# Two constants of the list scheduler's TensorE duration estimate, in a CG-attention kernel on eight cores

**Profiler page.** The page is one execution under the profiler, slowest core; times in us unless marked ns, Lnnn a source line. Parts: engine busy times, 40 slices in busy tenths (PEclk is TensorE's granted clock), DMA queues, the critical chain, the costliest instruction groups (busy, mean ns, idle before and its releaser), DMA issues.

```text
span 12313.1 us, 169855 instructions; the slowest of 8 cores (12287.8 to 12313.1 us)
## 1 busy us (share of the span) xinstructions
PE 6321.2 (51%) x53936; PEld 2423.8 (20%) x53936; DVE 7894.9 (64%) x12917; ACT 3465.3 (28%) x3730; POOL 1015.1 (8%) x484
## 2 busy tenths in 40 slices
PE   0144555555555555555555455555555555555555
PEld 0012222122221222122221222212222122212222
DVE  3047775577756777477764777567775677747775
ACT  0012332133321333213331233213332133322332
POOL 0000110011100111001110011001110011100110
PEclk9985555655555555655556555565556555565555
DMA  2010000100010000100001000100001000010000
GB/s 80 21 33 6 1 1 29 27 1 1 1 40 16 1 1 1 50 6 1 1 7 47 2 1 1 35 21 1 1 1 47 9 1 1 1 50 4 1 1 25
DMA packets 173484, 177.89 MB, mean 14 GB/s; under 512 B 94470, under 2 KB 102859, under 8 KB 172608
## 3 DMA queue, kind: packets, MB, share of 16 engines
q1 hardware_dynamic: 172608, 167.04, 4.6%
HBM read 139.46 MB, written 27.26 MB: 14 GB/s over the span
## 4 chain that ended last, share of the span: by engine, by line
DVE 35%; PE 25%; issue 17%; ACT 14%; DMA 7%; DVEq 1%; ACTq 0%; SPq 0%
PE pq L399 18%; ACT stg L462 8%; DVE q1b L414 7%; DVE landb L414 5%; PE pq L403 5%; DVE ptl L414 5%; ACT abcs L466 4%; DVE sqbf L414 3%; DVE rst L414 3%; DVE bsn L427 2%; DVE sqbf L427 2%; PE pq L410 2%; DVE khsc L419 2%; DMA out<-sqbf 1%; DVEq L59 1%
## 5 line engine op out<-in xcount | busy, mean ns | idle before, releaser
L466 ACT CAST abcs<-pq 128x1024 bf16<-128x1024 f32 x960 | 971.5, 1012 | 3635.0 <-DVE q1b L414 3476.6
L470 POOL TENSOR_TENSOR xst<-xst,q1b 128x1024 bf16<-128x1024 bf16 x480 | 1014.9, 2114 | 11200.7 <-DVE q1b L414 11200.7
L414 DVE TENSOR_TENSOR ptl<-abcs,pq 128x1024 bf16<-128x1024 bf16 x480 | 586.4, 1222 | 1595.3 <-PE pq L403 1553.5
L462 ACT ACTIVATE stg<-stg 4x1024 f32<-4x1024 f32 (+1 forms) x992 | 1045.3, 1054 | 1264.5 <-DMA stg<-x 656.0
L399 PE MATMUL pq<-sqbf,indl 128*4 128x512 bf16 x960 | 484.3, 606 | 1438.4 <-DVE sqbf L414 1438.4
L399 PE MATMUL pq<-landb,eloc 4*128 4x512 bf16 x1920 | 966.4, 603 | 483.1 <-DVE landb L414 483.1
L399 PE MATMUL pq<-q1b,indl 128*4 128x512 bf16 x1024 | 518.8, 605 | 890.7 <-DVE q1b L414 890.7
L462 ACT ACTIVATE stg<-pq 4x1024 f32<-4x1024 f32 x480 | 485.9, 1012 | 1444.2 <-PE pq L399 1443.3
L399 PE MATMUL pq<-epsrow,ones 1*4 1x512 bf16 x1024 | 516.2, 602 | 657.1 <-ACT stg L462 627.7
L414 DVE TENSOR_TENSOR ptl<-abcs,pst 128x1024 bf16<-128x1024 bf16 x480 | 752.3, 1567 | 51.2 <-ACT abcs L466 19.0
L462 ACT ACTIVATE stg<-land 4x1024 f32<-4x1024 f32 x480 | 506.7, 1056 | 684.1 <-DVE landb L414 684.1
(11 more groups left out here) (130 smaller groups left out, 8058.5 us busy)
## 6 DMA issues: line engine op xcount, KB each, us to landing
wmt<-WQKVT_BF SPq DMA_DIRECT2D x192, 256.0 KB, 2.6
stg<-x SPq DMA_DIRECT2D x32, 512.0 KB, 3.4
wrhs<-WO_BF SPq DMA_DIRECT2D x64, 256.0 KB, 2.6
stg<-x SPq DMA_DIRECT2D x64, 256.0 KB
wrhs<-WEFF_BF SPq DMA_DIRECT2D x64, 256.0 KB, 2.6
out<-sqbf SPq DMA_DIRECT2D x64, 256.0 KB
WQKVT_BF<-stg SPq DMA_DIRECT2D x24, 256.0 KB
stg<-Wq SPq DMA_DIRECT2D x8, 512.0 KB
```

The costliest lines, as they stand in the source:

```text
L414: return K.op("v", lambda e: e.tensor_tensor(out=out, in0=a, in1=b, op=op), reads, writes, out=out)
L462: return K.op("s", lambda e: e.activation(out=out, in_=in_, func=f, **kw), tuple(reads) + (CONSTS,), writes, out=out)
L466: return K.op("s", lambda e: e.copy(out=out, in_=in_), reads, writes, out=out)
L470: return K.op("p", lambda e: e.tensor_tensor(out=out, in0=a, in1=b, op=op), reads, writes, out=out)
```

**Timings so far.**

- median of 3 runs: 12308.1 us (12303.41 to 12311.03)
- profiled execution: 12314.67 us, its span 12313.1 us
- VectorE (DVE) busy: 7894.9 us, 64%
- TensorE (PE) busy: 6321.2 us, 51%
- ScalarE (ACT) busy: 3465.3 us, 28%
- GpSimd (POOL) busy: 1015.1 us, 8%
- chain that ended last: DVE 35%, PE 25%, issue 17%, ACT 14%, DMA 7%
- granted TensorE clock, slowest core: 0.563 of full

**Reference program.**

```python
xn = _layernorm(x)
x = x + attn(xn) + ffn(xn)
# attn: q, k = l2norm(silu(conv(xn @ Wq))), l2norm(silu(conv(xn @ Wk))); v = xn @ Wv
Hkk = decay * Hkk + w * (k k^T);  Hkv = decay * Hkv + w * (k v^T)     # scan over t
x = cg_solve(Hkk, q);  o = x @ Hkv

def cg_solve(Hkk, rhs):
    mv = lambda p: einsum(Hkk, p) + lamb * p
    x = 0; r = rhs; p = r; rs = sum(r * r)
    for _ in range(15):
        Ap = mv(p)
        alpha = rs / (sum(p * Ap) + 1e-12)
        x = x + alpha * p
        r = r - alpha * Ap
        rs_new = sum(r * r)
        p = r + rs_new / (rs + 1e-12) * p
        rs = rs_new
    return x
# ffn: xn @ (W + up_aux @ lora_up @ lora_down @ down_aux)^T + b
```

**Change tried.** The scheduler's estimate of a TensorE operation is 0.02 + 0.00065 us a column in place of 0.03 + 0.0008 us. Nothing else is edited. For 64 columns the estimate goes from 0.081 to 0.062 us, for 512 from 0.440 to 0.353 us. Both the simulated start times and the priorities (the tails) are computed from it.

```diff
 _SCHED_WIN = float(os.environ.get("SCHED_WIN", "0.01"))
 _SCHED_HOP = float(os.environ.get("SCHED_HOP", "0.1"))
+_SCHED_TK = float(os.environ.get("SCHED_TK", "0.02"))
+_SCHED_TC = float(os.environ.get("SCHED_TC", "0.00065"))
...
         elif ee == "t":
-            dur[i] = 0.03 + cols * 0.0008
+            dur[i] = _SCHED_TK + cols * _SCHED_TC
```

**Estimate beforehand.** VectorE's sequence with its waits was taken to set the CG unit's length, TensorE mattering by latency alone. A loss of 0.5 us in each of 480 units, 240 us, gave 12,540 us, range 12,020 to 12,780 us.

**After the run.** New time over old: 1.0202, so slower.

The changed kernel took 12556.05 us (12553.32 to 12570.36) against 12308.47 us, 2.0% longer: ratio 1.0202, 95% interval 1.0191 to 1.0214.

A forecast was written before the change was run, and what follows sets the result against it.

The forecast's parts named there:

- The order: In a CG unit, the 32 Gram matmuls' estimate falls from 2.6 to 1.97 us, so the mask product precedes the square.
- Neutral on TensorE: Ahead of the broadcast's pair, 14 matmuls become 16 and one lambda matmul; neutral, the rest hiding behind the evacuation.
- The size: Ahead of beta's product, 0.6 us idle replaces 0.20, plus 0.1 to 0.2 us queueing: 0.5 us a unit, 240 us.
- The other side: VectorE's 3.88 us gap takes a product or its awaited matmul ends sooner: 0.6 us a unit, 12,020 us; faster 0.38.

**Why the prediction was right.**

The main cause: the cheaper TensorE estimate makes the scheduler put VectorE's mask product (csc) ahead of the square of the residual (sqbf). The matmuls that sum the square then reach TensorE late, and VectorE, which needs the sum for beta's product (landb from pq), waits for it with too little work to cover the time. The CG solve has 480 units of 16.5 us (one CG step of one pair of head groups); each got 0.53 us longer, 252 us in all, and the kernel went from 12308.5 to 12556.1 us, where 12,540 were forecast. With VectorE's old order forced under the new constants the kernel took 12314.9 us (ratio 0.9996); with the changed order forced under the old constants, 12541.3 us (1.0179).

- **The order.** The prediction followed the scheduler's arithmetic for one steady unit: the 32 Gram matmuls fall from 2.6 to 1.97 us in the model, the mask product counts as ready 0.08 us before the residual update ends, and it has the longer tail. The trace after has that order, and also the 16 state matmuls and one lambda matmul ahead of the broadcast. Changing the estimate for narrow matmuls alone flipped the order (12880.0 us, ratio 1.0455, with a second swap on ScalarE), changing it for wide ones alone did not (12370.5 us, 1.0040).
- **Neutral on TensorE.** The lambda matmul ahead of the broadcast was called free. It was: the run with VectorE's old order kept it and lost nothing.
- **The size, in part by luck.** Forecast were 0.6 us of idle time in place of 0.20 ahead of beta's product and 0.1 to 0.2 us of queueing, together 0.5 to 0.6 us a unit, taken as 0.5. Measured were 0.88 us of idle time, which holds the queueing, so 0.68 more. But 0.19 us came back that the prediction had no term for. The operation behind the residual update starts 0.80 us after the update's start when it reads the update's result, as the square did (4411.09 to 4411.89), and 0.61 us after it when it does not, as the mask product now (4505.56 to 4506.17). From the residual product to the reduction of p*Ap this makes 8.85 against 8.37 us. The wait was underestimated and the return left out, and the two nearly cancel; the 0.1% by which the total missed is closer than the terms were.
- **The other side.** The prediction said that the time could fall if the wait in VectorE's long gap ended sooner. It read 3.88 us from the unit that it had; in most units the gap is 3.53 us, and the new order left it there. But it can be shortened, without any change of order, and the profile's name for it misled me: it put the gap down to the Gram matmuls, and 1.03 us of it was 15 needless waits. Without them the kernel before took 11854.9 us (ratio 0.9624) and the changed one 12107.6 us (0.9829), so the loss from the order stays what it was, 253 us.
- **Two smaller readings.** The prediction said that no instruction is added or removed. No operation is, but the waits follow the order: the trace after has 212 instructions more (170067 against 169855). They are not the loss: the steady unit has 18 waits ahead of the residual product in both kernels, and the kernel with the narrow estimate alone changed, the slowest of all (12880.0 us), has fewer instructions than the kernel before (168967). And a unit takes 16.5 us, not 16.7, which no term of the sum used.
- **Not foreseen.** VectorE's busy time fell by 466 us while the time rose. About 420 us of that is the product of the spread beta and p, 1.57 us before and 0.69 after; the other 45 us is time in which one operation starts before the one ahead of it ends, which is counted once. Before, that product overlapped GpSimd's addition to x (2.11 us); in the changed order the addition runs beside other operations. The saving is worth nothing, since it lies in the shadow of ScalarE's reciprocal: with GpSimd's addition cut to 16 columns, which leaves the rest of x without its sum, the old order has the short product too, VectorE's busy time falls by 421 us, and the kernel takes 12314.2 us (0.9996). The Trainium skill, in "SBUF — State Buffer", section "SBUF: two separate sides", says that a VectorE operation with two SBUF inputs and a GpSimd operation that reads SBUF shut each other out for a whole instruction; the trace agrees, with 1.57 us beside the addition and 0.69 us without it.

**What to carry to other kernels.**

Where a list scheduler places the work, a better estimate of one engine's durations is not a better schedule: follow one steady unit in the scheduler's own numbers, see which pair of ready operations changes places, and ask what each of them was hiding. Judge the new order by the wait that it uncovers on the path, not by busy time, which here moved the other way. And count the waits ahead of an operation on the path: where one wait on the last of a series implies the others, emit only that one.

**What the hardware showed that was not expected.**

A wait whose condition was already met cost VectorE about 0.07 us of its own. In the kernel before, the last of the state matmuls ended at 4424.15, the evacuation at 4425.03, and only then did the 18 waits ahead of the residual product run, the one for the evacuation first, one every 0.069 us. Two different edits give the same figure: 15 waits fewer shortened the gap by 1.03 us, 17 fewer by 1.17 us. The waits ended within 0.1 us of the Gram burst only because both start from the same evacuation and last about as long (1.1 us), and so the profile named the burst. What remains of the gap with one wait for the sixteen, 2.50 us, is broadcast and evacuation: 1.01 us of matmul, 1.01 us of ScalarE, handovers of 0.15 and 0.09 us ahead of them, and 0.24 us to the start. One thing stays open: in the units with a gap of 3.88 us, one of the 18 waits takes 0.42 us in place of 0.07, and no run shows why.

The other surprise is how much goes with one swap on ScalarE: with the exponential ahead of the evacuation the same VectorE order took 12880.0 us, ratio 1.0455. No run swaps these two alone.
